# Layer 1's attention scores on two halves of the array's rows, with loads and small operations on other engines

**Profile.** One profiled execution on the slowest core, in us unless ns is written; L12 is line 12 of the kernel. 1 busy time (PEld: TensorE's weight loads), 2 busy tenths in 40 slices (PEclk: granted clock), 3 DMA queues, 4 the chain that ended last, 5 costly groups with the idle time before them and its releaser, 6 DMA issues.

```text
span 324.8 us, 7467 instructions
## 1 busy us (share of the span) xinstructions
PE 292.7 (90%) x2576; PEld 230.1 (71%) x2576; DVE 210.2 (65%) x715; ACT 134.5 (41%) x315; POOL 102.5 (32%) x231
## 2 busy tenths in 40 slices
PE   3489476999689999999998999999999999999985
PEld 2365254896487787767875788878869787687784
DVE  6665926668748887889797867774676473553130
ACT  2141132424333345654454544554354345635621
POOL 2250030536714347304462235235432230021010
PEclk9999997599979999999999999999999999999999
DMA  7997799827530056033033030002003002100000
GB/s 232 224 174 151 205 228 207 186 65 203 118 96 0 3 135 155 19 85 78 1 91 88 23 88 6 4 18 55 26 0 93 21 0 55 41 17 8 16 18 16
DMA packets 33464, 26.38 MB, mean 81 GB/s; under 512 B 23428, under 2 KB 29668, under 8 KB 33332
## 3 DMA queue, kind: packets, MB, share of 16 engines
q1 hardware_dynamic: 31428, 23.12, 29.7%
q10 hardware_dynamic: 2000, 2.79, 2.9%
HBM read 19.51 MB, written 6.36 MB: 80 GB/s over the span
## 4 chain that ended last, share of the span: by engine, by line
PE 83%; DMA 8%; DVE 3%; issue 2%; POOL 1%; ACT 1%; SPq 1%; DVEq 0%; POOLq 0%
PE ps_work L1809 16%; PE ps_work L1949 14%; PE ps_pv L1906 9%; PE ps_work L1989 9%; PE ps_near L1858 5%; PE ps_far L1882 5%; DMA kq<-mxA_dram 3%; PE ps_near L1915 3%; PE ps_work L1838 3%; PE ps_far L1886 3%; DMA mxA_dram<-mtA 2%; PE ps_near L1809 2%; PE ps_near L1865 2%; DMA x_all<-in_x_dram 2%; PE ps_work L1796 2%; PE ps_work L1832 2%
## 5 line engine op out<-in xcount | busy, mean ns | idle before, releaser
L862 ACT ACTIVATE pt<-ps_far 128x512 f32<-128x512 f32 x96 | 55.6, 599 | 54.3 <-PE ps_far L1886 27.6
L1268 DVE TENSOR_REDUCE nmaxN<-ps_near 128x4 f32<-128x512 f32 x64 | 42.8, 684 | 16.1 <-PE ps_near L1858 15.7
L1906 PE MATMUL ps_pv<-pt,va 128*32 128x128 f32 x768 | 35.8, 286 | 0.0
L1264 DVE CUSTOM_DVE_ANT_0 ps_near<-ps_near,maskq 128x128 f32<-128x128 f32 x128 | 32.9, 325 | 4.2 <-PE ps_near L1865 4.2
L669 POOL TENSOR_TENSOR suhid<-suhid,wb 128x256 f32<-128x256 f32 x24 | 19.8, 834 | 38.0 <-DVE suhid L1386 20.1
L1989 PE MATMUL ps_work<-xht,upw 128*128 128x128 f32 x256 | 31.3, 277 | 0.5 <-ACT xht L871 0.5
L1989 PEld LDWEIGHTS ps_work<-xht,upw 128*128 128x128 f32 x256 | 29.8, 192 | 1.4 <-ACT xht L871 0.9
L1809 PE MATMUL ps_work<-dnw,ups_sb 128*128 128x256 f32 x128 | 29.2, 381 | 1.7 <-issue 1.7
L1949 PE MATMUL ps_work<-xht,wg_sb 128*128 128x128 f32 x192 | 28.0, 292 | 0.0
L1906 PEld LDWEIGHTS ps_pv<-pt,va 128*32 128x32 f32 x768 | 17.1, 110 | 14.9 <-issue 11.2
L702 POOL TENSOR_SCALAR_AFFINE_SELECT pt<-pt 128x512 f32<-128x512 f32 x32 | 20.0, 637 | 24.2 <-ACT pt L862 24.1
(11 more groups left out here) (146 smaller groups left out, 509.3 us busy)
## 6 DMA issues: line engine op xcount, KB each, us to landing
kq<-kq_dram SPq DMA_DIRECT2D x32, 128.0 KB, 3.5
kq_dram<-kqp SPq DMA_DIRECT2D x24, 128.0 KB, 2.7
qt<-xq_dram SPq DMA_DIRECT2D x48, 64.0 KB, 2.2
kq<-kq_dram SPq DMA_DIRECT2D x32, 64.0 KB, 2.9
xq_dram<-xqp SPq DMA_DIRECT2D x24, 64.0 KB, 1.7
upq_sb<-in_upq_dram SPq DMA_DIRECT2D x1, 1024.0 KB, 5.3
ups_sb<-in_ups_dram SPq DMA_DIRECT2D x4, 256.0 KB, 4.5
dns_sb<-in_dns_dram SPq DMA_DIRECT2D x2, 512.0 KB, 7.6
```

The source lines that it names most:

```text
L862: a.activation(pt_of(key, r)[:], heads(far.bank(key, r)[:], P), ACT.Exp, scale=float(HD0 if s == "A" else HD1) ** -0.5).then_inc(exp_ready, 1)
L1264: last = v.tensor_tensor_reduce(out=src[:, j * P:(j + 1) * P], in0=src[:, j * P:(j + 1) * P], in1=maskq[:], op0=ALU.add, op1=ALU.max, scal ...
L1268: v.tensor_reduce(dst, src, AX_X, ALU.max, negate=True).then_inc(near.done(key, r), 1)
L1906: last = m.matmul(pv.bank(use, r)[j * PVW:(j + 1) * PVW, (k % 4) * P:(k % 4 + 1) * P], value, pt_of(key, r)[:, j, :], start=True, stop=Tru ...
```

**Old kernel.**

| | before |
|---|---|
| median of 3 runs | 327.88 us (325.22 to 330.37) |
| the profiled execution's own time | 326.71 us |
| its span in the profile | 324.8 us |
| mean granted TensorE clock | 0.974 |
| PE busy | 292.7 us (90%) |
| PEld busy | 230.1 us (71%) |
| DVE busy | 210.2 us (65%) |
| ACT busy | 134.5 us (41%) |
| POOL busy | 102.5 us (32%) |
| share of the chain that ended last | PE 83%, DMA 8%, DVE 3% |

**Reference program.**

```python
x = x + _L0_xattn_ref(_layernorm(x), ctx_512, Wq, Wkv_expand, Wout)
x = x + _L0_ffn_ref(_layernorm(x), ...)
x = x + _L1_xattn_ref(_layernorm(x), ctx_512, ctx_512)
x = x + _L1_ffn_ref(_layernorm(x), ...)

def _L1_xattn_ref(q, k, v):          # NUM_Q_HEADS 32, NUM_KV_HEADS 8, D 8, G 4
    qh = q.reshape(B, S, KV, G, D).transpose(0, 2, 3, 1, 4)
    kh = k.reshape(B, S, KV, D).transpose(0, 2, 1, 3)
    vh = v.reshape(B, S, KV, D).transpose(0, 2, 1, 3)
    scores = jnp.einsum('bkgsd,bktd->bkgst', qh, kh) / scale
    weights = jax.nn.softmax(scores, axis=-1)
    out = jnp.einsum('bkgst,bktd->bkgsd', weights, vh)
    return out.transpose(0, 3, 1, 2, 4).reshape(B, S, E)
```

**Change tried.** In layer 1 the first half of the key heads stands on array rows 0 to 47 and the second on rows 64 to 111, in one key tile without zeros (`kb1`). A matmul takes one half alone, 48 rows in the first pass and 50 in the second, and matmuls of the two halves stand in turn, each half with its own PSUM bank. The first pass has 256 matmuls of 128 columns in place of 128 of 256; the second keeps its 64 of 512.

Copies of the transposed maxima move from VectorE to ScalarE, and the third (low) parts of keys and queries from VectorE to GpSimd. The loads of the remaining inputs, of scales and of dequantised weights move from SyncE's queue to ScalarE's; the inputs come in four groups of rows. Queries are loaded with 6 DMAs per row as before, but by part and half, the repeats by broadcast. Four matmuls on a tile of ones are added near the end, two before the last down product and two after it. The orders of all engines and of the four rings are new.

```diff
-        kz1 = sb("kz1", [P, 2, KV1 // 2, ROWS, P], BF16)
+        kb1 = sb("kb1", [P, KV1 // 2, ROWS, P], BF16)
...
-            def queries_in(r, s):
-                sp.wait_ge(xq_out[QUERY_PART[s]], 16 * (r + 1))
+            def queries_in(r, part, half):
+                sp.wait_ge(xq_out[part], 16 * (r + 1))
...
+                first, n = QUERY_PART.index(part), QUERY_PART.count(part)
+                to = qt1[r % 2][half * HALF + first * HD1:half * HALF + (first + n) * HD1].rearrange("p h t -> p (h t)")
+                sp.dma_start(to, xq_dram[r, part, half].rearrange("(o d h) t -> o d (h t)", o=1, d=HD1).broadcast_to(
+                    [n, HD1, NH1 // 2 * P])).then_inc(xq_in[r % 2], 16)
...
+            def low_p(r):
+                pool.wait_ge(kq_mid, r + 1)
+                wait_past(pool, kq_out[2], 16 * r)
+                g.tensor_tensor(kqp[:, 2], heads(kqres[:], P), kqp[:, 1], ALU.subtract).then_inc(kq_low, 1)
...
+            def rows_in(r, n):
+                first, last = GROUP_OF.index(n), GROUP_OF.index(n) + GROUP_OF.count(n)
+                act.dma_start(x_all[:, first:last, :], x[first:last].rearrange("r p d -> p r d")).then_inc(x_in[n], 16)
+                act.dma_start(ct_all[:, first:last, :], ctxt[first:last].rearrange("r p t -> p r t")).then_inc(ct_in[n], 16)
...
+            def copy_maxima(s, to, r):
...
+                a.activation(mt[to][:], near.bank(key, r)[0:n, 0:2 * P].bitcast(BF16), ACT.Copy).then_inc(near.done(key, r), 1)
...
+            def keep_busy(r, n):
...
+                for _ in range(2):
+                    last = m.matmul(pv.bank(key, 0)[:], spare[:, 0:P], spare[:], start=True, stop=True)
...
-            def natural(s, r, k):
...
-                    u, rows = k // 2, 2 * TERMS * HD1
-                    for jj in range(2):
-                        j = 2 * (k % 2) + jj
-                        last = m.matmul(to[:, jj * 2 * P:(jj + 1) * 2 * P], qt1[r % 2][0:rows, 4 * u + j, :], kz1[0:rows, :, u, r, :],
-                                        start=True, stop=True)
+            def natural_n(r, u):
+                keys = [("N", "nat", 2 * u + half) for half in range(2)]
+                for key in keys:
+                    wait_free(pe, near, key, r)
...
+                for j in range(4):
+                    for half in range(2):
+                        terms = slice(half * HALF, half * HALF + TERMS * HD1)
+                        last = m.matmul(near.bank(keys[half], r)[:, j * P:(j + 1) * P], qt1[r % 2][terms, 4 * u + j, :], kb1[terms, u, r, :],
                                         start=True, stop=True)
...
+                last.then_inc(near.full, 2)
...
-            def shifted(s, r, k):
...
-                    u, half, rows = k // 2, k % 2, 2 * TERMS * HD1 + 4
-                    last = m.matmul(to[:], kz1[0:rows, half, u, r, :], qt1[r % 2][0:rows, 4 * u:4 * u + 4, :], start=True, stop=True)
+            def shifted_b(r, u):
+                wait_past(pe, exp_ready, far.at(("B", 2 * u + 1), r) - 1)
...
+                for half in range(2):
+                    terms = slice(half * HALF, half * HALF + TERMS * HD1 + 2)
+                    last = m.matmul(far.bank(("B", 2 * u + half), r)[:], kb1[terms, u, r, :], qt1[r % 2][terms, 4 * u:4 * u + 4, :], start=True,
+                                    stop=True)
+                last.then_inc(far.full, 2)
...
+            keep_busy(0, 15)
             down(7)
+            keep_busy(0, 18)
```

More of the change, by code:

```diff
@@ L532, in _ @@
-            keys_queries_in(6, 0)
-            keys_queries_in(6, 5)
+            keys_queries_out(5, 0)
+            maxima_in("A", 3)
+            keys_queries_out(5, 1)
+            context_in(0, 0)
+            keys_queries_out(5, 2)
+            keys_queries_in(5, 3)
+            keys_queries_in(5, 4)
+            keys_queries_in(5, 1)
+            queries_out(0, 0)
+            keys_queries_in(5, 2)
+            keys_queries_in(5, 5)
+            maxima_out("A", 4)
+            queries_out(0, 1)
@@ new lines, in _ @@
+            keys_queries_in(5, 0)
+            maxima_in("A", 4)
+            keys_queries_out(6, 0)
+            queries_out(0, 2)
+            context_in(0, 1)
+            queries_in(0, 1, 1)
+            queries_in(0, 1, 0)
+            queries_in(0, 0, 0)
+            keys_queries_out(6, 1)
+            queries_in(0, 0, 1)
+            queries_in(0, 2, 1)
+            keys_queries_out(6, 2)
+            queries_in(0, 2, 0)
+            keys_queries_in(6, 4)
+            keys_queries_in(6, 5)
@@ L536, in _ @@
             maxima_in("A", 5)
+            queries_out(1, 2)
+            queries_out(1, 1)
+            keys_queries_out(7, 1)
+            keys_queries_out(7, 0)
+            queries_in(1, 1, 1)
+            queries_in(1, 0, 1)
+            queries_in(1, 2, 1)
+            keys_queries_in(7, 4)
+            keys_queries_in(7, 1)
+            queries_in(1, 1, 0)
+            keys_queries_in(7, 3)
+            queries_in(1, 2, 0)
+            keys_queries_in(7, 2)
+            queries_in(1, 0, 0)
@@ new lines, in _ @@
+            keys_queries_out(7, 2)
+            maxima_out("B", 0)
+            keys_queries_in(7, 5)
+            maxima_in("B", 0)
+            queries_out(2, 0)
+            maxima_out("A", 6)
+            queries_out(2, 1)
+            keys_queries_in(7, 0)
+            queries_out(2, 2)
+            maxima_in("A", 6)
+            queries_in(2, 2, 1)
+            queries_in(2, 0, 1)
+            queries_in(2, 2, 0)
+            queries_in(2, 1, 1)
+            queries_in(2, 0, 0)
+            queries_in(2, 1, 0)
@@ L583, in _ @@
+            maxima_in("B", 4)
+            queries_out(5, 1)
+            queries_out(5, 2)
+            queries_in(5, 1, 1)
+            store(0)
+            queries_in(5, 1, 0)
+            queries_in(5, 2, 0)
+            queries_in(5, 0, 0)
+            queries_in(5, 2, 1)
+            queries_in(5, 0, 1)
+            store(1)
             queries_out(6, 0)
-            store(1)
+            maxima_out("B", 5)
+            queries_out(6, 2)
             queries_out(6, 1)
-            queries_in(6, 1)
@@ L608, in _ @@
+            queries_in(7, 1, 0)
+            queries_in(7, 2, 1)
+            queries_in(7, 2, 0)
+            queries_in(7, 0, 0)
+            queries_in(7, 0, 1)
+            store(4)
             maxima_out("B", 7)
             maxima_in("B", 7)
-            store(4)
             store(5)
@@ L751, in _ @@
             causal(3, 3)
+            low_n(0)
+            layernorm_rstd("A", 2)
+            hidden_weighed(1, 0)
+            low_p(6)
+            hidden_weighed(1, 1)
+            hidden_weighed(1, 2)
             router_weights(2)
-            values(1)
+            layernorm_rstd("M", 1)
             causal(4, 0)
+            causal(4, 1)
+            causal(4, 2)
+            values(0)
             hidden_weighed(2, 0)
+            causal(4, 3)
+            low_n(1)
+            layernorm_rstd("A", 3)
@@ L811, in _ @@
+            hidden_weighed(6, 2)
+            layernorm_rstd("A", 7)
+            layernorm_rstd("M", 6)
+            low_n(6)
+            values(5)
             router_weights(7)
@@ L873, in context_high @@
             def context_high(r):
-                act.wait_ge(ct0_in, 16)
-                act.wait_ge(ct_in, 16)
+                for n in range(4):
+                    act.wait_ge(ct_in[n], 16)
                 a.activation(ckp[:, 0, :], ct_all[:].rearrange("p r t -> p (r t)"), ACT.Copy).then_inc(ck_high, 1)
@@ L957, in spread_weights @@
                 a.activation(wb[:, 4 * k:4 * k + n, :], heads(work.bank(key, r)[:, 0:n * P], P), ACT.Copy).then_inc(work.done(key, r), 1)
+            out_weights_in(0)
+            rows_in(0, 1)
+            rows_in(0, 2)
+            rows_in(0, 3)
+            transposed(work, ("P", "xt"), xht0[:], 0)
             lora_in(0)
-            transposed(work, ("P", "xt"), xht0[:], 0)
             high_p(0)
@@ L995, in _ @@
+            values_p(2)
+            attended_t("A", 1, 0)
+            transposed(near, ("A", "at"), aot[:], 1)
+            moe_down_weights_in(0)
+            transposed(work, ("M", "xt"), xht1[:], 0)
+            exps("A", 2, 0)
+            exps("A", 2, 1)
+            tanh(0, 0)
             softmax_of_two(0)
-            tanh(0, 0)
+            copy_lora(0, 1)
+            high_p(5)
+            up_scales_in(0, 1)
+            exps("A", 2, 2)
             tanh(0, 1)
+            exps("A", 2, 3)
@@ L1008, in _ @@
             attended_t("A", 2, 0)
+            copy_lora(0, 2)
+            middle_p(5)
+            tanh(1, 0)
+            exps("A", 3, 0)
+            exps("A", 3, 1)
             softmax_of_two(1)
-            transposed(work, ("P", "xt"), xht0[:], 5)
+            values_p(3)
+            copy_lora(0, 3)
+            high_p(6)
+            exps("A", 3, 2)
             high_n(0)
             transposed(near, ("A", "at"), aot[:], 2)
-            high_p(5)
+            middle_p(6)
```

(471 more changed lines are left out.)

1354 lines of the change are left out of this document (482 added, 872 removed), and 130 rows, old and new, of tables (FAR, NEAR, PV, WORK).

**Effect.** Run time went up by 11.1%.

The changed kernel took 363.15 us as the median of 4 runs (362.74 to 367.81) beside 327.88 us for the kernel before; the ratio is 1.111, with a 95% interval of 1.101 to 1.122. It is 35 us slower, where 309 us were forecast. The ratios here leave out runs that lie more than 1.5% above the fastest of their kernel, so they can differ a little from the quotient of two medians.

What follows compares the result with a forecast made beforehand. TensorE was taken to bound the kernel from 120 to 280 us. From 328 us, 20 off TensorE and 5 off the start, plus 6 for banks and latency, gave 309 us, range 297 to 322.

Steps and rivals of the forecast that it cites:

- 20 us off TensorE: Both score passes of layer 1: paired half matmuls save 9.0 us in the first and 11.6 us in the second.
- 5 us off the start: At the start, where the first maxima need 5.81 us to land behind weight loads: later weight loads give back about 5 us.
- 6 us for latency and banks: Added cost: pairs take both score banks, so VectorE and TensorE alternate more; third parts gain latency on GpSimd; 6 us together.
- The halves do run side by side: Layer 1 scores: matmuls of the two key halves, on disjoint array rows, overlap in pairs.
- value products that overlap on quarters of the columns: Evidence for overlap of disjoint array parts: 768 matmuls of 286 ns took 35.8 us, 47 ns each.
- The strongest way to the other side: Layer 1 halves run one after the other, bank overlap lost, no start gain: about 340 us; slower overall had 0.07.
- 14.6 forecast: First score pass of layer 1: 128 pairs at 114 ns take 14.6 us instead of 23.6, saving 9.0 us.
- 11.6 forecast: Second score pass of layer 1: if pairs overlap, 32 times 362 ns is 11.6 us instead of 23.2.

**Why the prediction was wrong.**

**Main cause: the query loads of layer 1 run on too few DMA engines.** To place a query part several times in the stack of one half's rows, the new loads broadcast it with the copies, 3 or 2, as the slowest dimension (a part placed once has no copies to order). While the last row's loads finish, the profile shows 0.20 of 16 DMA engines at work, against 0.47 before, and TensorE waits 22.4 us in all for query loads, against none. The kernel before with only its query loads put into this form rose from 324.4 to 368.3 us. The changed kernel with the copies as the inner dimension, 8 being the slowest, fell from 363.2 to 343.5 us; with loads of 256 bytes a row in place of 4096 it took 334.4 us. So the transfers are 28 of the 36 us lost (0.084 of 0.111, by the ratios to the kernel before).

**The step that failed: the sum had no term for the loads.** The prediction counted 20 us off TensorE, 5 us off the start and 6 us for latency and banks, and left out that every row's queries come by other DMAs than before. The diff showed the new pattern; the number of loads, 6 a row, and their bytes were the same, so nothing seemed to change. Before, a load landed 2.2 us after its issue and no wait of TensorE named one, and I took this for granted in the new form. The loads are 28 of the 54 us between the forecast and the measured time; even without them the kernel took 334.4 us and not 309, so the terms that were in the sum failed too, as told below.

**The lower clock made the stops dearer.** The spans with full and with small loads are 365.9 and 332.1 us (the first is of an execution 4.7 us above its kernel's median). Of the 33.8 us between them, 20.8 us are more idle time on TensorE (65.4 against 44.6) and 13.0 us are more busy time for the same work (300.5 against 287.5), at a mean clock of 0.925 against 0.99. By the clock's records TensorE is busy for 42.8 us at the level of 1.2 GHz with full loads, against 3.3 us with small ones. In the changed kernel TensorE stops at 166.2 us and waits for a row's queries. In single microseconds of that stop and after (the eighth figure is the granted clock):

```profile
167.00:168.00 1.00, 0.00 (x0) 0.00 (x0) 0.00 (x0) 0.00 (x0) 0.16 (x1) 1.00 0.16 66
168.00:169.00 1.00, 0.00 (x0) 0.00 (x0) 0.00 (x0) 0.00 (x0) 0.00 (x0) 0.78 0.15 61
169.00:170.40 1.40, 0.00 (x0) 0.00 (x0) 0.00 (x0) 0.00 (x0) 0.00 (x0) 0.50 0.04 18
```

The clock goes to the level of 1.2 GHz during the stop, and the work behind it begins there. The timeline shows the eight matmuls that end the stop and a group of the same form ten microseconds later:

```profile
170.50 0.61 PE L1887 MATMUL ps_near<-kb,qt 48*128 48x128 bf16 x8 [4.32 <-DMA qt<-xq_dram]
...
180.40 0.40 PE L1887 MATMUL ps_near<-kb,qt 48*128 48x128 bf16 x8
181.08 0.39 PE L1914 MATMUL ps_far<-qt,kb 50*128 50x512 bf16 x2
```

**The halves do run side by side, as forecast.** It was predicted that matmuls on rows 0 to 47 and 64 to 111 overlap, from value products that overlap on quarters of the columns. It holds for the rows too. At full clock the 8 first-pass matmuls of a group take 0.40 us and two of the second pass 0.39 us. In the records of the instructions the second matmul of each pair of 512 columns starts 3 to 6 ns after the first. The kernel before needed 0.60 us for either (four matmuls of 256 columns, two of 512):

```profile
174.56 0.60 PE L1858 MATMUL ps_near<-kz,qt 96*128 96x256 bf16 x4
...
202.73 0.60 PE L1882 MATMUL ps_far<-qt,kz 100*128 100x512 bf16 x2
```

The strongest way to the other side that was named, halves that run one after the other, with 340 us, was not what happened: the kernel got slower by another way.

**The saving of 20 us was mis-sized.** The prediction took 20 us off TensorE for the two passes over the scores. It took this as the fall of two groups' busy time, and these fell nearly as said: 23.6 to 14.2 us (14.6 forecast) and 23.2 to 12.7 us (11.6 forecast). But a group's busy time holds the start and end of each matmul, during which the neighbours already run (one of the first pass lasts 216 ns by the median, eight together 0.40 us), so it is not time that the engine would gain. The timeline's differences, 0.20 and 0.21 us for 32 groups each, make 13 us. With small loads in both kernels, at the same mean clock of 0.99, TensorE's whole busy time fell by only 4.7 us, from 292.2 to 287.5. Where the other 8 us went was not traced.

**The 5 us at the start did not come.** Later weight loads were to shorten the start. TensorE's busy time in the first 40 us went from 24.56 to 21.97 us (8.24 and 13.73 in two halves), so it stands 2.6 us longer there. The weight loads, now issued by ScalarE in between, run beside layer 0's query and key transfers: TensorE waits 8.0 us for these loads, and its chain has pieces of 6.22 and 8.09 us in such transfers at 64 and 75 us. In the kernel before the largest piece of the chain in a transfer of keys, queries or maxima was 5.81 us, for the maxima. That the weight loads lengthen these pieces was not tested by itself.

**Latency and banks, taken at 6 us, were not measured apart.** With small loads in both kernels TensorE stands 10.1 us longer with the change, 6.2 us of it after 140 us, where the order and the pairs of banks act. In that stretch its waits for VectorE's maxima and ScalarE's exponentials, which free the banks of the scores, are 3.3 us against 0.2, and 1.4 us are still waits for query loads. That the total comes near 6 us does not show that the term was right, and no run tried the latency of GpSimd.

**What to carry to other kernels.**

When an operand's place in the rows changes, follow the DMAs that put it there: equal bytes and an equal number of loads say nothing while the slowest dimension of the access pattern differs, and the DMA share of a stretch in which nothing else moves tells how many engines carry them (0.20 of 16 here, about 3). A gain in matmul time is better read from the timeline's start-to-end of a step at full clock than from the busy time of its group: 13 us against 20 here, where the engine's whole busy time fell by 4.7 us. A stop of TensorE costs the wait and then, at the lower clock, part of the work behind it.

**What was not expected of the hardware.**

The issue of a query load on SyncE took 633 ns (median) in the new form against 370 ns. It stayed at 632 ns with loads of a sixteenth of the bytes, at 660 ns with 8 as the slowest dimension and at 624 ns in the kernel before with broadcast loads. Within the changed kernel the records give about 380 ns for loads of one copy, 630 ns for two and 710 ns for three. So the added time goes with the broadcast pattern and not with the size or the engines used. Six loads of a row hold SyncE for 3.82 us in place of 2.80 us.

The order of two dimensions of one access pattern, with the same bytes in the same packets of 4096, was worth 19 us of 363.
